# Layer-norm column sums: accumulating ones-matmuls on the chunks in place of adder trees on VectorE

## The diff under test

VectorE's `stats` goes away with its four call sites. TensorE sums each of the 8 chunks of X by a ones-matmul that accumulates in one PSUM bank, and then each of the 8 squares in another as soon as ScalarE has written it: 16 matmuls per tile where there were 2. ScalarE's wait for a free square buffer is now on the matmul that read it (`t_sq`), no longer on VectorE's addition (`v_sqa`). Everything else stays.

```diff
@@ -249,29 +249,6 @@
             def dep():
                 ve.drain()
 
-            def stats(ln, n):
-                a, z = ln["tiles"][n]
-                w = z - a
-                j = ln["j0"] + n
-                x8, sqa = pv(ln["tr"], w), pv(ln["tr"] + 512, w)
-                if j < 5:
-                    ve.wait_ge(x_in[j], 16)
-                if j:
-                    ve.wait_ge(t_stat, j)
-                dep()
-                tt(x8, xv(0, a, z), xv(1, a, z), ALU.add)
-                for k in range(2, DC):
-                    dep()
-                    tt(x8, x8, xv(k, a, z), ALU.add)
-                for k in range(DC):
-                    sq = pv(ln["sq"] + (k % 2) * 512, w)
-                    ve.wait_ge(s_sq, 8 * j + k + 1)
-                    dep()
-                    if k == 0:
-                        tt(sqa, sq, sq, ALU.max).then_inc(v_sqa, 1)
-                    else:
-                        tt(sqa, sqa, sq, ALU.add).then_inc(v_sqa, 1)
-
             def rows(ln, n):
                 a, z = ln["tiles"][n]
                 w = z - a
@@ -317,13 +294,11 @@
             def ffn(f, guard):
                 ln = f["ln"]
                 tiles = ln["tiles"]
-                stats(ln, 0)
                 rows(ln, 0)
                 norm(f, 0, 0)
                 for n, (a, z) in enumerate(tiles):
                     w = z - a
                     if n + 1 < len(tiles):
-                        stats(ln, n + 1)
                         rows(ln, n + 1)
                     for e in range(DC):
                         q = 8 * (f["i0"] + n) + e
@@ -391,9 +365,7 @@
                 for m in range(8):
                     q = 16 * i + m
                     if i + 1 < N1:
-                        if m == 0:
-                            stats(ln, i + 1)
-                        elif m == 1:
+                        if m == 1:
                             rows(ln, i + 1)
                             rows_tail(ln, i + 1)
                     if q >= 2:
@@ -503,11 +475,9 @@
                 j = ln["j0"] + n
                 if j < 5:
                     ac.wait_ge(x_in[j], 16)
                 for k in range(DC):
                     if 8 * j + k >= 2:
-                        ac.wait_ge(v_sqa, 8 * j + k - 1)
+                        ac.wait_ge(t_sq, 8 * j + k - 1)
                     act(pv(ln["sq"] + (k % 2) * 512, z - a), xv(k, a, z), AF.Square
                         ).then_inc(s_sq, 1)
 
@@ -520,7 +490,7 @@
                 def R(r):
                     return pr(ln["rw"] + r * 512, w)
 
-                ac.wait_ge(t_stat, j + 1)
+                ac.wait_ge(t_sq, 8 * (j + 1))
                 if n:
                     ac.wait_ge(t_bc, j)
                 act(R(0), PS[ln["bk"][0]][0:1, :w], AF.Copy, scale=1.0 / D)
@@ -601,13 +571,18 @@
                 a, z = ln["tiles"][n]
                 w = z - a
                 j = ln["j0"] + n
-                pe.wait_ge(v_sqa, 8 * (j + 1))
+                if j < 5:
+                    pe.wait_ge(x_in[j], 16)
                 if n:
                     pe.wait_ge(s_row, ROW_S[j])
-                pe.matmul(PS[ln["bk"][0]][0:1, :w], ONESC[:, :], pv(ln["tr"], w),
-                          start=True, stop=True)
-                pe.matmul(PS[ln["bk"][1]][0:1, :w], ONESC[:, :], pv(ln["tr"] + 512, w),
-                          start=True, stop=True).then_inc(t_stat, 1)
+                for k in range(DC):
+                    pe.matmul(PS[ln["bk"][0]][0:1, :w], ONESC[:, :], xv(k, a, z),
+                              start=k == 0, stop=k == DC - 1)
+                for k in range(DC):
+                    pe.wait_ge(s_sq, 8 * j + k + 1)
+                    mm = pe.matmul(PS[ln["bk"][1]][0:1, :w], ONESC[:, :],
+                                   pv(ln["sq"] + (k % 2) * 512, w), start=k == 0, stop=k == DC - 1)
+                    mm.then_inc(t_sq, 1)
 
             def bcast(ln, n):
                 a, z = ln["tiles"][n]
```

More of the change, by code:

```diff
@@ L87, in build_nc @@
         s_prm, v_prm = S("s_prm"), S("v_prm")
-        s_sq, v_sqa = S("s_sq"), S("v_sqa")
-        t_stat, t_bc = S("t_stat"), S("t_bc")
+        s_sq, t_sq = S("s_sq"), S("t_sq")
+        t_bc = S("t_bc")
         s_row, v_row = S("s_row"), S("v_row")
@@ L505, in stats @@
                     ac.wait_ge(x_in[j], 16)
-                if j == 5 or j == 10:
-                    pass
                 for k in range(DC):
                     if 8 * j + k >= 2:
-                        ac.wait_ge(v_sqa, 8 * j + k - 1)
+                        ac.wait_ge(t_sq, 8 * j + k - 1)
                     act(pv(ln["sq"] + (k % 2) * 512, z - a), xv(k, a, z), AF.Square
```

## What the kernel has to compute

```python
def _layernorm(x, axis=-1, eps=1e-5):
    m = jnp.mean(x, axis=axis, keepdims=True)
    v = jnp.var(x, axis=axis, keepdims=True)
    return (x - m) / jnp.sqrt(v + eps)

# x: (4, 4096, 1024); ffn: 1024 -> 4096 (gelu) -> 1024
x = x + 0.5 * ffn(_layernorm(x), w1, b1, w2, b2)
x = x + attn(_layernorm(x), ...)   # RMS norm, in-projection 1024 -> 2048, conv, two scans, out-projection
x = x + 0.5 * ffn(_layernorm(x), w1, b1, w2, b2)
```

## The kernel as it stood

| | before |
|---|---|
| time, median of 3 runs | 5267.81 us (5053.55 to 5854.34) |
| profiled execution, its own time | 5058.53 us |
| its span on the slowest core | 5056.8 us |
| granted TensorE clock, 8 cores | 0.969 to 0.972 |
| TensorE (PE) busy | 4749.9 us, 94% |
| VectorE (DVE) busy | 628.2 us, 12% |
| ScalarE (ACT) busy | 397.0 us, 8% |
| PE's share of the chain that ended last | 92% |
| PE idle at L607 until VectorE, 14 times | 108.2 us |

### Profiler output for the unedited kernel

How to read it: one execution, slowest core, us unless ns; L and a number is a source line. 1 busy time by engine, 2 the same in 40 slices (tenths; PEclk the granted TensorE clock), 3 DMA queues, 4 the chain that set the end, 5 groups by cost and what they waited for, 6 DMA issues and landing times.

```text
span 5056.8 us, 30277 instructions; the slowest of 8 cores (5044.2 to 5056.8 us)
## 1 busy us (share of the span) xinstructions
PE 4749.9 (94%) x11924; PEld 2272.9 (45%) x11924; DVE 628.2 (12%) x931; ACT 397.0 (8%) x628; POOL 100.9 (2%) x190
## 2 busy tenths in 40 slices
PE   6999999999999997899979798799999999999998
PEld 3455545545545553444534333344444444444443
DVE  2010010010010001543223311201000100100000
ACT  1100100100100101011000000111001000100100
POOL 0000000000000000000000000000000000000000
PEclk9999999999999998899989999899999999999999
DMA  4222222222222222233421111122222222222222
GB/s 125 88 83 88 95 77 89 90 81 92 88 83 87 92 88 67 83 117 109 130 90 34 58 29 29 33 75 75 83 81 78 75 88 75 69 89 79 79 81 73
DMA packets 116236, 407.97 MB, mean 81 GB/s; under 512 B 13825, under 2 KB 20097, under 8 KB 116097
## 3 DMA queue, kind: packets, MB, share of 16 engines
q1 hardware_dynamic: 103298, 362.43, 22.1%
q0 software_dynamic: 12800, 43.61, 2.5%
HBM read 379.73 MB, written 26.25 MB: 80 GB/s over the span
## 4 chain that ended last, share of the span: by engine, by line
PE 92%; DVE 3%; DMA 2%; issue 1%; ACT 1%; DVEq 1%; SPq 0%; ACTq 0%; POOL 0%; POOLq 0%
PE ps L661 36%; PE ps L646 36%; PE ps L700 8%; PE ps L723 5%; PE ps L754 5%; DVE pool L241 2%; DMA pool<-gate_sc 1%; ACT pool L496 1%; PE ps L729 1%; DVEq L250 1%; PE ps L607 0%; DMA pool<-win_cat 0%; PE ps L609 0%; DVE pool L287 0%; DMA X<-T_fm 0%
## 5 line engine op out<-in xcount | busy, mean ns | idle before, releaser
L646 PE MATMUL ps<-pool 128*128 128x436 f32 (+1 forms) x4608 | 1822.6, 558 | 21.5 <-DVE pool L241 21.5
L661 PE MATMUL ps<-pool 128*128 128x436 f32 (+1 forms) x4608 | 1823.6, 558 | 2.2 <-ACT pool L496 2.2
L646 PEld LDWEIGHTS ps<-pool 128*128 128x128 f32 x4608 | 877.5, 190 | 966.8 <-issue 966.8
L661 PEld LDWEIGHTS ps<-pool 128*128 128x128 f32 x4608 | 876.2, 190 | 954.8 <-issue 954.8
L700 PE MATMUL ps<-pool 128*128 128x436 f32 x1280 | 481.4, 539 | 21.5 <-DVE X L241 21.5
L700 PEld LDWEIGHTS ps<-pool 128*128 128x128 f32 x1280 | 247.1, 194 | 257.8 <-issue 257.8
L496 ACT ACTIVATE pool<-ps,smalls_s 128x436 f32<-128x436 f32 (+1 forms) x328 | 212.8, 649 | 1795.4 <-PE ps L646 1565.2
L247 DVE SCALAR_TENSOR_TENSOR X<-pool,smalls_s,X 128x436 f32<-128x436 f32 (+1 forms) x72 | 51.0, 708 | 2084.9 <-ACT pool L496 2084.9
L723 PE MATMUL ps<-pool 128*128 128x436 f32 (+1 forms) x640 | 242.7, 542 | 43.0 <-DMA pool<-win_cat 31.2
L241 DVE TENSOR_TENSOR pool<-pool 128x436 f32<-128x436 f32 (+3 forms) x136 | 85.9, 631 | 1535.1 <-ACT pool L496 1525.2
L754 PE MATMUL ps<-pool 128*128 128x512 f32 x512 | 230.6, 614 | 10.9 <-DVE pool L241 10.9
(11 more groups left out here) (44 smaller groups left out, 599.0 us busy)
## 6 DMA issues: line engine op xcount, KB each, us to landing
pool<-w1r SPq DMA_DIRECT2D x288, 512.0 KB, 3.3
pool<-w2r SPq DMA_DIRECT2D x288, 512.0 KB, 3.3
pool<-in_wr SPq DMA_DIRECT2D x80, 512.0 KB, 3.6
X<-T_fm SPq DMA_DIRECT2D x5, 1744.0 KB, 21.8
x_sc<-pool POOLq DMA_DIRECT2D x40, 218.0 KB, 3.1
gate_sc<-pool POOLq DMA_DIRECT2D x40, 218.0 KB, 3.1
pool<-gate_sc POOLq DMA_DIRECT2D x32, 256.0 KB, 3.0
out_fm<-X POOLq DMA_DIRECT2D x32, 256.0 KB, 2.6
```

The costliest lines, as they stand in the source:

```text
L646: mm = pe.matmul(PS[m % 2][:, :w], pv(f["wb1"] + (m % 2) * 1024 + k * 128, 128), pv(lnx + k * w, w), start=k == 0, stop=k == DC - 1)
L661: mm = pe.matmul(PS[2 + e % 2][:, :w], pv(f["wb2"] + (q % 2) * 1024 + j * 128, 128), pv(f["ht"] + jj * w, w), start=jj == 0, stop=jj == HC ...
```

## Expected

The prediction took TensorE, busy 94% of the span, to bound the kernel. It summed 5058.5 + 15 (feed-forwards) + 38 (in-projection) + 3 (starts) to about 5114 us and predicted 5112 us, 5088 to 5155, in 8 cases of 10.

## Measured

Slower: a run takes 1.1% more time than it did.

| | before | after |
|---|---|---|
| time, median of all executions | 5162.52 us (4 runs, 5053.55 to 5854.34) | 5422.0 us (4 runs, 5110.89 to 5731.26) |
| profiled execution, its own time | 5058.53 us | 5110.89 us |
| span of its slowest core | 5056.8 us | 5109.2 us |
| TensorE (PE) busy | 4749.9 us, 94% | 4888.6 us, 96% |
| VectorE (DVE) busy | 628.2 us | 495.1 us |

The changed kernel takes 1.011 times as long (95% interval 1.0067 to 1.0154); the profiled executions differ by 52 us. In some executions of either kernel the cores of one die or of both show a lower granted clock and take longer (in the one of 5731.26 us one die stood at 0.864 to 0.869, the other at 0.960 to 0.979); the medians in the table hold such executions, and the ratio leaves them out.

What follows compares the result with a forecast made beforehand.

Steps and rivals of the forecast that it cites:

- the base of the sum and of the range: Whole kernel: the terms were added to 5058.5 us, giving about 5114 us; predicted 5112 us, 5088 to 5155.
- The terms of the change itself: All tiles and stage starts: plus 15 us in feed-forwards, 38 us in the in-projection, 3 us at three starts.
- A float32 matmul of 436 tokens costs 0.73 us: TensorE's matmuls: 187.32 us / 256 = 0.73 us each at the full clock; the change adds 14 per tile.
- In-projection, plus 38 us: the main term: In-projection, four tiles: sums cost 2.9 us before, 12.5 us after, plus 9.6 us each, 38 us together.
- Feed-forward, plus 15 us for seven tiles: Feed-forwards: 10.2 us becomes 12.5, plus 2 us four times, plus 2.5 us for the three of 512 tokens.
- The double buffer of squares costs little: Square sums in each feed-forward tile: 8 at 0.73 us or a little more despite buffer refills, about 6.7 us.
- Sums in a wait cost only what exceeds it, and the wait itself costs the half clock: Feed-forward wait before: 10.2 us, 7.16 us idle and 3.0 us in two half-clock sums; after, 12.5 us at full clock.
- The strongest way to the other side: Ones-matmuls: clock falls to half, 224 cost up to 0.73 us more each, near 5240 us; slower by over 2% 0.11.
- Starts, plus 3 us: Three stage starts: from a cold clock 16 matmuls take about as long as before, about plus 3 us for all.
- VectorE's 90 us or so saved, off the path: VectorE's trees: the 90 us or so saved lie off the path, except in waits already counted.

## Review

### Why the prediction was right or wrong

The main cause first. The change makes this kernel slower by a ratio of 1.011 (5058.53 to 5110.89 us in the profiled executions), because in the in-projection it put 16 ones-matmuls, 12.4 us, into TensorE's order where the sums had cost 2.9 us (4.6 in the first tile): 36.6 us over four tiles. There VectorE had added up the chunks and squares under an output block of the main product, and TensorE waited 1.3 us for it. With the trees put back in the in-projection alone the kernel took 5066.89 us. So that stage with its start is 41 us of the 52 by the stretches (36.6 + 4.7) and 44 by the times.

- **The step that failed: the base of the sum and of the range.** The forecast was 5112 us, 5088 to 5155, and the measured median of four executions is 5422.0 us. The prediction added its terms to 5058.5 us, the one profiled execution of the kernel before, and had no term for executions at a lower granted clock, although the median before of 5267.81 us and the highest time of 5854.34 us were in view. The runs showed the size of that missing term: three of the four recorded executions of the changed kernel had a die at a mean granted clock of 0.864 to 0.933 and took 5356.85 to 5731.26 us, 246 to 620 us more than the fourth. Two further executions, of 5111.33 and 5177.54 us, are not in that median. In the one of 5356.85 us the four cores of the other die spanned 5098.6 to 5108.8 us, as they do when both dies have the full clock. Why the clock of a die is lower in some executions stays open, and so does whether the change makes that more frequent (three executions of four; of the kernel before two of four took as long, 5267.81 and 5854.34 us).
- **The terms of the change itself: plus 56 us in the sum, plus 53 in the forecast.** At the full clock the changed kernel took 5110.89 and 5111.33 us, 52 us more than before, so direction and size hold. The sum gives 5114.5 us and the forecast 5112; the prediction does not say where the 2 us went.
- **A float32 matmul of 436 tokens costs 0.73 us, and one with a single column of weights as much.** Right: 16 of them without any wait between took 11.73 us, 0.73 us each. The Trainium skill, on the page "FP8 and Floating Point Precision", section "TensorE Precision Notes", says that a true float32 product is four passes through the array. An estimate from that, 4 x 436 columns at 2.4 GHz, is 0.727 us, and the trace agrees. That the output has one column out of 128 saved nothing here.
- **In-projection, plus 38 us: the main term.** Right in mechanism, 36.6 us in the traces. The first tile had lost 4.6 us before, not 2.9, which had been passed over.
- **Feed-forward, plus 15 us for seven tiles.** Right in mechanism: the forecast of 12.5 us per tile met 12.43. The closeness of the sum is in part luck. The three tiles of 512 tokens cost 2.9 us more each, not 2.5, so that the stretches grew by 17.8 us; and the second product behind them no longer has 3.9 us of half clock, for which the sum had no term. That leaves 13.9 us.
- **The double buffer of squares costs little.** Right: with four square buffers in place of two the stretch fell by 0.7 us, from 12.43 to 11.73. The hand-over is not what makes the sums long.
- **Sums in a wait cost only what exceeds it, and the wait itself costs the half clock.** Right: in the feed-forwards TensorE had stood idle 7.16 us until VectorE's sum of squares, the granted clock fell to 0.50 (1.2 GHz), and the two ones-matmuls took 3.0 us instead of 1.5. Eight more matmuls with unused results put in the wait of the kernel before took the stretch from 10.15 to 8.61 us and the time down by 13 us. The Trainium skill, "TensorE: Matmul & The Clock Gate", section "HAM oscillation — how this bites in real kernels", has this pattern: a wait that lets the clock fall and is paid again in the matmuls behind it; the trace agrees, 0.50 for the 3 us behind the wait.
- **The strongest way to the other side: the clock falls during the one-column sums, near 5240 us.** It did not happen: the granted clock was 1.00 over the whole 12.43 us of sums. Its price was not worked out consistently either: 224 matmuls at 0.73 us more are 164 us, which on top of 5112 is 5276 us at the most.
- **Starts, plus 3 us.** 4.1 us, and the closeness hides a step that was missed. At the first start and at the second feed-forward's, 16 matmuls took about as long as the trees (-0.1 and -0.5 us). The in-projection's start grew by 4.7 us (23.8 to 28.5): before, VectorE had finished the chunk sums at 1989.9 us, 8 us before the last mask matmul was done, and only the squares were left; now all 16 matmuls stand behind it, the first of them at the half clock (the 8 chunk sums take 8.1 us there, 5.9 elsewhere).
- **VectorE's 90 us or so saved, off the path.** VectorE was busy 133 us less, and nothing came back for it outside the waits.

Left open: the half-and-half kernel (chunk sums by ones-matmuls in every tile, squares by the tree) has no time with all cores at the full clock, only spans of three cores, 5018.5 to 5028.9 us where 5038 had been expected; and no total at the full clock was had with the change undone in the feed-forwards alone.

### What to carry to other kernels

Moving a reduction from an idle engine to the matmul engine is priced place by place. Where the matmul engine waited for that reduction anyway, 8 matmuls (5.9 us) in a wait of 7.2 us cost nothing and kept its clock up; where the other engine worked under a running product, every matmul cost its full 0.73 us, although it had one column. By the stretches the best split moves the chunk sums alone, and only in the feed-forwards and at the stage starts: 10.15 us fell to 7.88 in a feed-forward tile, while the same split cost 3.7 us more in each in-projection tile. That split was not run as one kernel. And if the median and the best execution of a kernel lie 4% apart, say which of them a forecast is for.

### What the runs showed of the hardware that was not expected

Ones-matmuls of one column did not let the clock fall: 12.43 us of nothing else had a granted clock of 1.00, and behind a 7.16 us wait 3 us of them at 0.50 were followed by 23.7 us at 1.00 in the second product. Most stretches were repeated from core to core, chip to chip and kernel to kernel within 0.02 us (12.43 or 12.44, 10.15 to 10.17, 2.86 to 2.88), so they decided between theories on a chip on which the times of a single kernel spread over 5151 to 5905 us. Not all are: the first in-projection tile before the change took 3.5 to 6.3 us from core to core.
